# A Mamba block and a linear-attention block in one kernel: one x_proj product, an earlier first decay, FiLM rows inside the loop, 32-row products tile by tile

## The chip, the cores and the metric

One of the eight cores of a Trainium2 chip runs the whole program. The metric is the device time of one execution in microseconds (us). The core has a matrix engine (TensorE, PE in the profile; PEld is its weight load), a vector engine (VectorE, DVE), an activation engine (ScalarE, ACT), a general engine (GpSimd, POOL) and DMA queues, here mostly issued by SyncE (SP). The engines run their own instruction lists and meet only through semaphores: `wait_ge(s["name"], n)` holds an engine, and everything behind it in its list, until the named count is reached.

## The reference

The input x is 32 sequences of 32 steps with 128 features; `cond` is 32 x 256. All data are fp32.

```
shift, scale, gate = split(silu(cond) @ ada_w.T + ada_b)
xn   = layernorm(x) * (1 + scale) + shift
x_in, z = split(xn @ in_proj_w.T)                  # 256 channels each
u    = silu(causal_conv4(x_in) + conv_b)
dt_r, B, C = split(u @ x_proj_w.T, [64, 80])       # 64 + 16 + 16 rows
dt   = softplus(dt_r @ dt_proj_w.T + dt_proj_b)
h_t  = h_{t-1} * exp(dt_t * A) + dt_t * u_t * B_t  # 16 states per channel
y    = (sum over states of h_t * C_t + D * u) * silu(z)
x1   = x + gate * (y @ out_proj_w.T)
q, k, v = projections of layernorm(x1); q softmax over each head's 8 columns,
          k softmax over the 32 steps (masked); y1 = q @ (k.T @ v)
out  = x1 + silu(layernorm(y1) * (1 + film scale) + film shift) @ film_out_W + b
```

FiLM scale and shift are two rows of 128 per sequence, from `cond`.

## The kernel before, in words

Work is cut into two chunks (c = 0, 1) of 16 sequences, 512 tokens, which are four tiles of 128 tokens. The 256 channels are two halves (h = 0, the lead half, and h = 1, the side half) of 128 partitions. Every engine's list is written out by hand, in the order in which it stands in the code; there is no planner. A 128 x 512 fp32 product on TensorE is recorded as two passes; a transpose of 128 columns as one.

**Prologue.** Layernorm and the adaptive scale give xn (L751, L755); `in_proj_x` (L1070) and `in_proj_z` (L1075) follow; ACT and DVE make the convolution (L479, L769) and ACT the silu (L484). Then `project_dt` and `project_bc` (L1082, L1100) multiply the same u by two slices of the x_proj weights, 64 and 32 rows, into two banks; DVE's `first_rows` (L785, L787) copies both to SBUF. `dt_proj` (L1092) and the softplus on ACT (Abs, Exp, Ln at L529 to L537) give dt (L778). `spread_first` (L1116) copies B's first row to all partitions, so that DVE can make the drive of the first state itself (`u_first` L793, `drive_first` L799). SP writes the B and C rows to DRAM (L289) and reads them back spread over the partitions (L298, L308). POOL makes dt * u (L392) and then sets dt at the first step of each sequence to a huge number (`cut_starts`, L399), so that the decay there is 0 and the scan starts anew. `keep_warm` (L1280) issues dummy 128 x 128 products on zeros, two passes each.

**Loop.** 32 steps i: 16 states for each chunk. In each, ACT writes both halves' decays exp(dt * A) (`decay_lead` L551, `decay_side` L566); POOL makes the lead drive (L363, or both halves where i is in `SIDE`, L360); elsewhere the side drive is made transposed by ACT (L577) and turned back by PE (`turn_drive` L1058); DVE scans each half (L811, L815, L819) and multiplies the lead state by C (`weigh`, L827); POOL does so for the side state (`weigh_side`, L371); PE adds the products up in PSUM through an identity product (`sum_states`, L1143, the "sums" below). Chunk 1's prologue runs inside chunk 0's steps, chunk 0's attention inside chunk 1's. PE's order within a step is the two pending sums, then the turn of the next drive, then extras.

**Tail.** Chunk 1's gate (L840), `out_proj` (L1152), layernorm, attention and FiLM. `key_values` (L1233) multiplies 32 x 128 pieces of v and k, one sequence each: a tile holds four sequences in four 32-row groups, `j`. `attend` (L1242) has 32 output rows for each sequence. `turn_spread` (L1206) spreads a column per sequence over its 32 tokens, for k's inverse sums and for the two FiLM factors of chunk 1 (`turn_film`). `head_blocks` (L903) masks the products on DVE. Chunk 0's FiLM is a product on DVE (`film`, L938), a sum on POOL (L416) and a silu on ACT (L634); chunk 1's is done in the token layout (L928, L933).

Of the kernel before, what the change touches and what calls it, by code (L numbers as in the profile page):

```python
# [17 lines left out]
P = 128  # L18
# [7 lines left out]
BCR = 2 * N  # L26
MASKED = -1e30
# [5 lines left out]

LOADS = [(0, 1), (1, 1), (2, 2)] + [(i, 4) for i in range(4, 2 * N, 4)]
# [3 lines left out]
PACK_SSM = [("ident", P), ("in_w", 2 * DI), ("conv_w", HALVES * CONV), ("conv_b", HALVES), ("xp_dt", HALVES * R),  # L38
            ("xp_bc", HALVES * BCR), ("dt_w", DI), ("a_log", HALVES * N),
# [13 lines left out]
def mamba_attention_kernel(nc, x, pack_ada, pack_ssm, pack_att, rows, key_rows, mask_row, mask_tok, film_ob, out):  # L53
# [3 lines left out]
    with ExitStack() as ctx:  # L57
# [38 lines left out]
        xp_dt = ssm("xp_dt").rearrange("p (h r) -> p h r", h=HALVES)  # L96
        xp_bc = ssm("xp_bc").rearrange("p (h r) -> p h r", h=HALVES)
        dt_w = ssm("dt_w")[0:R + 1, :].rearrange("r (h d) -> r h d", h=HALVES)
# [44 lines left out]
        bc_rows = shared("bc_rows", [BCR, CT])  # L143
        dt_r = shared("dt_r", [R + 1, CT])
# [58 lines left out]
        bc_banks = [side_ps, w0]  # L203
        film_banks = [lead_ps[1], lead_ps[0]]
        gate_banks = [side_ps, lead_ps[0]]
        bc_tok_banks = [lead_ps[0], w0]
        film_bank = lead_ps[1][:, 0:2 * B]

# [4 lines left out]
        def parts_of(c):  # L213
# [15 lines left out]
            bc_mm rows_ready bc_T bc_tok_ready dtu_T dtu_tok_ready dtr_mm dtr_ready dt_mm sp_abs sp_exp_ready sp_ready dt_ready  # L229
            dtu_ready b_first u_first starts_cut drive_ready drive_first drive_tok_ready drive_T hc_side decay_ready scan_done hc_ready y_mm0 y_mm1  # L230
# [4 lines left out]
            stat2 aggr2 var2 away2 rstd2 shift2 hat2 hat2_T film_T film_tok_ready kinv_T weights_ready film_scaled fm_ready fh_ready fs_ready fo_mm res_ready""".split()  # L235
        s = {name: sem(name) for name in names}

        def batches(ap):
            return ap.rearrange("p (b t) -> p b t", t=S)

# [37 lines left out]
        def _(sync):  # L278
# [7 lines left out]
            def rows_out(c):  # L286

                sync.wait_ge(s["rows_ready"], c + 1)
                sync.dma_start(bc_dram[c][:, :], bc_rows[c][:, :]).then_inc(bc_out[c], 16)  # L289
                sync.wait_ge(bc_out[c], 16)  # L290
# [40 lines left out]
        def _(gp):  # L331
# [44 lines left out]
            nc.gpsimd.memset(dt_r[0][:, :], 1.0).then_inc(s["cleared"], 1)  # L376
# [36 lines left out]
            def film_shift(c):  # L413
                gp.wait_ge(s["fm_ready"], c + 1)
                gp.wait_ge(s["film_affine"], 3)
# [1029 lines left out]
```

## Time and profile before

| | us |
|---|---|
| median of 3 runs | 183.45 (181.39 to 188.84) |
| the profiled execution | 182.97 |
| its span in the trace | 180.8 |

Engine busy time in that span: PE 158.0 us (87%), DVE 147.3 (81%), POOL 114.5 (63%), ACT 111.0 (61%). The span has four parts: the prologue to the first scan (0 to 31.4 us), the loop (to 143.4), the end of the sums (to 150.4) and chunk 1's tail. 182.97 less 180.8 is 2.17 us around the span. Times below are from the span's start. A busy share is an average over stages: what counts in a stage is which wait ends last there. An "x8" at the end of a row counts instructions, the number in front of it is the time from the start of the first to the end of the last.

### The profile page before, as it was taken

Reading aid. Unit: us, or ns where it says so; the run is one execution under the profiler, and the core shown is the slowest. Engines: PE = TensorE matmul, PEld = TensorE weight load, DVE = VectorE, ACT = ScalarE, POOL = GpSimd, SP = SyncE. Lnnn points to the kernel's source line nnn. Section 1 sums busy time; section 2 is a strip of 40 time slices with the busy share of each in tenths; the row PEclk is TensorE's granted clock in tenths of the full one; section 3 lists DMA queues with packets and bytes.
Section 4 is the critical chain, followed back from the end, with each engine's and each line's share of the span. In section 5 each row is a group of like instructions: output and inputs, shape, how many; then the busy total and the mean of one; then the engine's idle time right before and its main releaser. Section 6 shows DMA issues by size and latency. Waiting matters only on the chain.

```text
span 180.8 us, 2470 instructions
## 1 busy us (share of the span) xinstructions
PE 158.0 (87%) x784; PEld 92.9 (51%) x784; DVE 147.3 (81%) x248; ACT 111.0 (61%) x231; POOL 114.5 (63%) x104
## 2 busy tenths in 40 slices
PE   7999996299986999957579989999877999989993
PEld 7964366244342343423226435446244677669792
DVE  0648838995999996899969999999999639889392
ACT  2037572887759896994757958987889200154601
POOL 3294206999668999699997699999776000160220
PEclk9999999859999999999999999999999999999999
DMA  5810019962190060684049028051000000000003
GB/s 174 327 15 0 0 45 245 429 279 125 47 377 40 2 236 14 233 277 187 0 141 308 16 116 326 27 172 60 0 0 0 4 0 0 2 0 4 4 0 116
DMA packets 5646, 19.65 MB, mean 109 GB/s; under 512 B 687, under 2 KB 2737, under 8 KB 3842
## 3 DMA queue, kind: packets, MB, share of 16 engines
q1 hardware_dynamic: 5250, 18.28, 28.3%
q10 hardware_dynamic: 288, 1.15, 1.7%
q0 software_dynamic: 96, 0.07, 0.4%
q8 instruction: 6, 0.10, 0.2%
q14 instruction: 6, 0.05, 0.1%
HBM read 18.85 MB, written 0.66 MB: 108 GB/s over the span
## 4 chain that ended last, share of the span: by engine, by line
PE 42%; DVE 25%; issue 16%; POOL 12%; ACT 2%; DVEq 0%; POOLq 0%
PE y_ps L1143 9%; DVE lead_ps L811 7%; POOL hc L371 5%; PE lead_ps L1280 5%; DVE hc L827 5%; PE w L1070 4%; PE y_ps L1280 3%; POOL dtu L392 3%; POOL drive L363 2%; DVE side L819 2%; PE side_ps L1058 2%; PE w L1082 2%; PE w L1092 2%; PE w L1233 2%; DVE u L769 2%
## 5 line engine op out<-in xcount | busy, mean ns | idle before, releaser
L1143 PE MATMUL y_ps<-hc,ssm_sb 128*128 128x512 f32 x128 | 62.3, 610 | 5.9 <-POOL hc L371 3.1
L371 POOL TENSOR_TENSOR hc<-side,c_bc 128x512 f32<-128x512 f32 x31 | 39.4, 1272 | 1.8 <-issue 1.8
L1143 PEld LDWEIGHTS y_ps<-hc,ssm_sb 128*128 128x128 f32 x128 | 22.7, 192 | 32.4 <-issue 23.5
L811 DVE TENSOR_TENSOR_SCAN lead_ps<-lead_ps,drive 128x512 f32<-128x512 f32 x32 | 39.0, 1219 | 0.4 <-ACT lead_ps L551 0.4
L363 POOL TENSOR_TENSOR drive<-dtu,b_bc 128x512 f32<-128x512 f32 x23 | 29.3, 1274 | 8.0 <-DVE side L819 4.1
L551 ACT ACTIVATE lead_ps<-dt,a_neg 128x512 f32<-128x512 f32 x32 | 21.9, 684 | 15.7 <-DVE hc L827 12.4
L819 DVE TENSOR_TENSOR_SCAN side<-side,side_ps 128x512 f32<-128x512 f32 x23 | 27.6, 1199 | 4.2 <-PE side_ps L1058 4.2
L577 ACT ACTIVATE drive_tok<-dtu_tok,bc_tok 128x128 f32<-128x128 f32 x92 | 29.1, 388 | 1.5 <-PE side_ps L1058 1.4
L1058 PEld LDWEIGHTS side_ps<-ssm_sb,drive_tok 128*128 128x128 f32 x92 | 10.6, 144 | 26.9 <-DVE side L819 18.2
L1058 PE MATMUL side_ps<-ssm_sb,drive_tok 128*128 128x128 f32 x92 | 15.1, 288 | 9.6 <-DVE side L819 8.3
L345 POOL TENSOR_TENSOR ln_rstd<-ln_var,half_neg 128x4 f32<-128x4 f32 x6 | 6.2, 1034 | 25.0 <-DVE ln_var L736 25.0
L827 DVE TENSOR_TENSOR hc<-lead_ps,c_bc 128x512 f32<-128x512 f32 x32 | 21.3, 667 | 0.1
L360 POOL TENSOR_TENSOR drive<-dtu,b_bc 128x1024 f32<-128x1024 f32 x8 | 18.9, 2360 | 2.0 <-DVE side L819 2.0
L566 ACT ACTIVATE side<-dt,a_neg 128x512 f32<-128x512 f32 x23 | 16.3, 709 | 0.3 <-POOL hc L371 0.3
L815 DVE TENSOR_TENSOR_SCAN side<-side_ps,drive 128x512 f32<-128x512 f32 x9 | 10.8, 1200 | 0.4 <-ACT side_ps L566 0.4
L769 DVE SCALAR_TENSOR_TENSOR u<-w,ssm_sb,u 128x496 f32<-128x496 f32 (+2 forms) x12 | 8.2, 713 | 3.2 <-ACT u L479 3.0
L392 POOL TENSOR_TENSOR dtu<-dt,u 128x512 f32<-128x512 f32 x4 | 5.9, 1463 | 7.8 <-DVE dt L778 7.8
L1280 PE MATMUL lead_ps<-warm_in 128*128 128x128 f32 x48 | 9.3, 369 | 1.0 <-POOL warm_in L374 1.0
L1280 PEld LDWEIGHTS lead_ps<-warm_in 128*128 128x128 f32 x48 | 8.9, 279 | 1.9 <-POOL warm_in L374 1.0
L598 ACT ACTIVATE x1n<-lead_ps,att_sb 128x256 f32<-128x256 f32 x1 | 0.6, 563 | 14.8 <-PE lead_ps L1058 14.8
L1280 PE MATMUL y_ps<-warm_in 128*128 128x128 f32 x76 | 9.4, 276 | 0.0
L1280 PEld LDWEIGHTS y_ps<-warm_in 128*128 128x128 f32 x76 | 8.9, 192 | 0.8 <-issue 0.8
(213 smaller groups left out, 242.1 us busy)
## 6 DMA issues: line engine op xcount, KB each, us to landing
b_bc<-bc_rows_dram SPq DMA_DIRECT2D x7, 1024.0 KB, 6.6
c_bc<-bc_rows_dram SPq DMA_DIRECT2D x7, 1024.0 KB, 4.7
att_sb<-in_pack_att_dram ACTq DMA_DIRECT2D x1, 707.0 KB, 7.1
ssm_sb<-in_pack_ssm_dram SPq DMA_DIRECT2D x1, 566.0 KB, 6.7
x_sb<-in_x_dram SPq DMA_DIRECT2D x2, 256.0 KB, 5.8
c_bc<-bc_rows_dram SPq DMA_DIRECT2D x2, 256.0 KB, 4.4
b_bc<-bc_rows_dram SPq DMA_DIRECT2D x1, 512.0 KB, 5.9
c_bc<-bc_rows_dram SPq DMA_DIRECT2D x1, 512.0 KB, 6.7
```

The costliest lines, as they stand in the source:

```text
L360: tt(drive[:, i % RD, :, :], dtu[c][:, :, :], row.unsqueeze(1).broadcast_to([P, HALVES, CT]), ALU.mult)\
L363: tt(drive[:, i % RD, 0, :], dtu[c][:, 0, :], row, ALU.mult).then_inc(s["drive_ready"], 1)
L371: tt(hc[:, i % RC, 1, :], side[:, i % RH, :], c_bc[:, i // GROUP % RG, i % GROUP, :], ALU.mult)\
L551: A(lead_ps[i % 2][:, :], dt[c][:, 0, :], ACT.Exp, scale=a_neg[:, n:n + 1]).then_inc(s["decay_ready"], 1)
L566: A(to, dt[c][:, 1, :], ACT.Exp, scale=a_neg[:, N + n:N + n + 1]).then_inc(s["decay_ready"], 1)
L577: A(drive_tok[:, k % RT, t, :], dtu_tok[c][:, t, :], ACT.Copy, scale=bc_tok[c][:, t, n:n + 1])\
L811: V.tensor_tensor_scan(to, to, drive[:, i % RD, 0, :], 0.0, ALU.mult, ALU.add).then_inc(s["scan_done"], 1)
L819: V.tensor_tensor_scan(to, to, side_ps[:, :], 0.0, ALU.mult, ALU.add).then_inc(s["scan_done"], 1)
L827: V.tensor_tensor(hc[:, i % RC, 0, :], lead_ps[i % 2][:, :], c_bc[:, i // GROUP % RG, i % GROUP, :], ALU.mult)\
L1058: last = nc.tensor.transpose(bank[:, t * P:(t + 1) * P], src(t), ident)
L1143: mm(y_ps[h][:, :], ident, hc[:, i % RC, h, :], start=(n == 0), stop=(n == N - 1)).then_inc(s[f"y_mm{h}"], 1)
L1280: last = mm(bank[:, 0:P], warm_in[:, :], warm_in[:, :], start=True, stop=True)
```

## The change

- One x_proj product of 96 rows for each half (`project`) and one copy (`first_rows` for chunk 0, `copy_rows` for chunk 1) take the place of two products and two copies. B and C now sit on partitions 64 to 95, so `spread_first` and `turn_bc` use a 32-row tile there.
- The first decays (step 0, both halves) no longer wait for POOL's `cut_starts`: DVE zeroes the first column of each sequence in the two banks, and ACT writes only the other 31 columns. `adaptive(1)` moves from the loop's step 0 to between DVE's first drives.
- `film_factors` moves from behind `dt_proj` to ahead of `in_proj_x(0)`, its DVE constants to behind `adaptive(0)`; `keep_warm` counts change.
- `turn_film` and its ACT copies move from the tail to steps 13 to 16 of the loop. Chunk 0's FiLM becomes 16 ACT silu instructions of 32 columns with scale and bias.
- In the steps of `ORDER`, PE's order within the step changes; in step 15, POOL's `weigh_side` goes ahead of `drive_step`.
- At the loop's end the two `keep_warm` groups go, and `key_values(0)` takes two places (not three) ahead of the pending sums of step 30.
- `key_values` and `attend` go tile by tile over the four places j, and `attend` waits for all four blocks. DVE's `query_sums(1)` goes ahead of `head_blocks(1)`.

```diff
+ORDER = {2: "0T1", 9: "1T0", 10: "1T0"}
+WEIGH_FIRST = (15,)
...
+        first_ps = [y_ps[0], lead_ps[1]]
...
+                if i > 0 and i in WEIGH_FIRST:
+                    weigh_side(i - 1)
                 if i + LEAD < CHUNKS * N:
                     drive_step(i + LEAD)
-                if i > 0:
+                if i > 0 and i not in WEIGH_FIRST:
                     weigh_side(i - 1)
...
             def decay_lead(i):
                 c, n = i // N, i % N
-                if n == 0:
-                    act.wait_ge(s["starts_cut"], HALVES * c + 1)
                 if i == 0:
                     act.wait_ge(s["a_ready"], 1)
-                    act.wait_ge(s["bc_tok_ready"], 1)
+                    act.wait_ge(s["dt_ready"], 1)
+                    act.wait_ge(s["starts_zero"], 1)
+                    A(later(lead_ps[0][:, :]), later(dt[0][:, 0, :]), ACT.Exp, scale=a_neg[:, 0:1]).then_inc(s["decay_ready"], 1)
+                    return
...
+            def film_batches():
+                act.wait_ge(s["film_affine"], 3)
+                act.wait_ge(s["hat2_T"], 1)
+                for b in range(CB_):
+                    cols = slice(b * S, (b + 1) * S)
+                    A(fh[0][:, cols], att_banks[0]["yT"][0][:, cols], ACT.Silu, bias=film_add[:, b:b + 1],
+                      scale=film_mul[:, b:b + 1]).then_inc(s["fs_ready"], 1)
...
-                dve.wait_ge(s["dtr_mm"], 1)
+                dve.wait_ge(s["rows_mm"], 1)
                 dve.wait_ge(s["cleared"], 3)
-                V.tensor_copy(dt_r[0][0:R, :], w0[0:R, :]).then_inc(s["dtr_ready"], 1)
-                dve.wait_ge(s["bc_mm"], 1)
-                V.tensor_copy(bc_rows[0][:, :], bc_banks[0][0:BCR, :]).then_inc(s["rows_ready"], 1)
+                V.tensor_copy(x_rows[0][0:XR, :], w0[0:XR, :]).then_inc(s["rows_ready"], 1)
...
+            def zero_starts():
+                dve.wait_ge(s["gate_ready"], CHUNKS)
+                for bank in (lead_ps[0], side_ps):
+                    V.memset(batches(bank[:, :])[:, :, 0:1], 0.0).then_inc(s["starts_zero"], 1)
...
             adaptive(0)
+            film_constants()
             conv_taps(0)
...
-            film_constants()
-            for h in range(HALVES):
-                u_first(h)
-            for h in range(HALVES):
-                steps_dt(0, h)
-                drive_first(h)
+            zero_starts()
+            u_first(1)
+            u_first(0)
+            steps_dt(0, 0)
+            drive_first(0)
+            adaptive(1)
+            steps_dt(0, 1)
+            drive_first(1)
...
+            query_sums(1)
             head_blocks(1, range(TB))
-            query_sums(1)
             query_inverses(1)
-            film(0)
...
-                for j in places:
-                    rows = slice(j * S, (j + 1) * S)
-                    if j == 3 and c == 0:
-                        pe.wait_ge(s["kv_ready"], 1)
-                    for t in range(TILES):
+                for t in range(TILES):
+                    for j in places:
+                        rows = slice(j * S, (j + 1) * S)
                         last = mm(att_banks[c]["kv"][j][:, t * D:(t + 1) * D], v_sb[c][rows, t, :], k_tok[rows, t, :],
                                   start=True, stop=True, tile_position=(j * S, 0))
...
-                for j in range(TB):
-                    pe.wait_ge(s["kv_ready"], TB * c + max(j + 1, 2))
-                    for t in range(TILES):
+                pe.wait_ge(s["kv_ready"], TB * (c + 1))
+                for t in range(TILES):
+                    for j in range(TB):
...
             in_proj(0)
-            keep_warm(lead_ps[1], 4)
+            film_factors()
+            keep_warm(lead_ps[0], 3)
...
-            project_dt(0, (0,))
-            project_bc(0, (0,))
-            project_dt(0, (1,))
-            project_bc(0, (1,))
-            pe.wait_ge(s["z_ready"], HALVES)
-            keep_warm(y_ps[1], 3)
+            project(0, (0,))
+            project(0, (1,))
             dt_proj(0, (0,))
             spread_first()
             dt_proj(0, (1,))
-            film_factors()
-            turn_bc(0)
             in_proj(1)
-            keep_warm(y_ps[1], 16)
+            pe.wait_ge(s["z_ready"], HALVES)
+            keep_warm(y_ps[1], 10)
+            turn_bc(0)
             turn_dtu(0)
...
+                if c == 1 and n == 14:
+                    key_values(0, (0, 1))
+                for what in ORDER.get(i, "10T"):
...
                 if c == 0 and n == 7:
-                    project_dt(1)
+                    project(1)
                 if c == 0 and n == 8:
                     dt_proj(1)
                 if c == 0 and n == 9:
-                    project_bc(1)
-                if c == 0 and n == 10:
                     turn_bc(1)
+                if c == 0 and n == 13:
+                    turn_film(0)
                 if c == 0 and n == 14:
                     turn_dtu(1)
+                if c == 0 and n == 15:
+                    turn_film(1)
...
-                if c == 1 and n == 14:
-                    key_values(0, (0, 1, 2))
             sum_states(CHUNKS * N - 2, 1)
-            pe.wait_ge(s["hc_ready"], CHUNKS * N - 1)
-            keep_warm(lead_ps[0], 5)
             sum_states(CHUNKS * N - 1, 0)
-            keep_warm(lead_ps[0], 4)
             sum_states(CHUNKS * N - 1, 1)
             out_proj(1)
             key_bias(1)
-            key_values(0, (3,))
+            key_values(0, (2, 3))
...
             turn_k_inv(1)
-            turn_film(0)
             turn_y(0)
-            turn_film(1)
             attend(1)
+            pe.wait_ge(s["weights_ready"], 1)
+            keep_warm(y_ps[0], 8)
             film_out(0)
-            pe.wait_ge(s["weights_ready"], 1)
-            keep_warm(y_ps[0], 14)
             turn_y(1)
```

## Rows read from the trace of the kernel before

**Rows 1.** Chain of waits, prologue: start us, length us, engine, tile, line.

```profile
20.13 0.98 PE side_ps L1100 x2
21.11 0.86 PE y_ps L1280 x6
```

**Rows 2.** Timeline, prologue: start us, length us, engine, line, operation, idle before.

```profile
5.84 2.61 PE L1289 MATMUL w<-cond_s,ada_sb 128*128 128x32 f32 x12
...
20.17 0.68 DVE L785 COPY dt_r<-w 64x512 f32<-64x512 f32 x1 [0.43 <-PE w L1082]
...
26.64 0.63 ACT L537 ACTIVATE sp<-sp 128x512 f32<-128x512 f32 x1
...
30.69 0.69 ACT L551 ACTIVATE lead_ps<-dt,a_neg 128x512 f32<-128x512 f32 x1 [3.25 <-POOL dt L399]
```

**Rows 3.** Stretches: from:to, length, each engine's busy us, granted clock, DMA.

```profile
33.00:35.60 2.60, 0.00 (x0) 0.00 (x0) 2.51 (x4) 2.60 (x8) 2.60 (x2) 0.79 1.05 436
...
38.00:41.30 3.30, 3.30 (x8) 1.75 (x8) 3.30 (x5) 2.41 (x4) 3.30 (x3) 0.50 0.55 231
...
95.00:139.00 44.00, 40.29 (x148) 20.41 (x147) 43.76 (x61) 36.80 (x85) 37.09 (x32) 1.00 0.29 105
```

**Rows 4.** Timeline of DVE in the loop: every idle time over 0.5 us.

```profile
44.16 1.22 DVE L819 TENSOR_TENSOR_SCAN side<-side,side_ps 128x512 f32<-128x512 f32 x1 [1.88 <-PE side_ps L1058]
...
68.83 1.22 DVE L819 TENSOR_TENSOR_SCAN side<-side,side_ps 128x512 f32<-128x512 f32 x1 [1.04 <-PE side_ps L1058]
...
73.02 1.22 DVE L819 TENSOR_TENSOR_SCAN side<-side,side_ps 128x512 f32<-128x512 f32 x1 [1.24 <-PE side_ps L1058]
...
91.81 0.69 DVE L840 TENSOR_TENSOR g<-y_ps,z_s 128x512 f32<-128x512 f32 x1 [1.67 <-PE y_ps L1143]
```

**Rows 5.** Timeline of POOL in the loop, steps 12 to 15.

```profile
74.38 1.27 POOL L363 TENSOR_TENSOR drive<-dtu,b_bc 128x512 f32<-128x512 f32 x1 [1.68 <-PE y_ps L1143]
...
86.08 2.36 POOL L360 TENSOR_TENSOR drive<-dtu,b_bc 128x1024 f32<-128x1024 f32 x1
88.39 1.27 POOL L371 TENSOR_TENSOR hc<-side,c_bc 128x512 f32<-128x512 f32 x1
```

**Rows 6.** Timeline of PE in the loop, step 9.

```profile
68.66 1.91 PE L1100 MATMUL w<-u,ssm_sb 128*32 128x512 f32 x4
```

**Rows 7.** Timeline at the end of the loop, PE and DVE.

```profile
139.60 2.26 PE L1233 MATMUL w<-k_tok,v_sb 32*128 32x128 f32 x24
...
142.66 0.69 DVE L834 TENSOR_TENSOR hc<-side,c_bc 128x512 f32<-128x512 f32 x1
...
144.47 1.28 PE L1280 MATMUL lead_ps<-warm_in 128*128 128x128 f32 x10
...
147.33 1.02 PE L1143 MATMUL y_ps<-hc,ssm_sb 128*128 128x512 f32 x2
...
150.41 0.69 DVE L845 TENSOR_TENSOR x<-lead_ps,gate_tok 128x512 f32<-128x512 f32 x1
```

**Rows 8.** Timeline of the tail, PE and DVE.

```profile
163.11 0.27 PE L1233 MATMUL w<-k_tok,v_sb 32*128 32x128 f32 x1
...
163.11 0.27 PE L1233 MATMUL y_ps<-k_tok,v_sb 32*128 32x128 f32 x1
...
163.60 0.69 DVE L903 TENSOR_TENSOR kv<-y_ps,att_sb 128x512 f32<-128x512 f32 x1 [0.31 <-PE y_ps L1233]
...
166.00 0.68 DVE L889 TENSOR_REDUCE q_sum<-q_exp 128x64 f32<-128x512 f32 x1
...
166.57 1.06 PE L1206 MATMUL lead_ps<-ssm_sb,film_mul 128*32 128x128 f32 x32
...
169.04 2.44 PE L1242 MATMUL y_ps<-kv,q_cm 128*32 128x128 f32 x32
...
171.51 0.69 DVE L917 TENSOR_TENSOR y<-y_ps,k_soft 128x512 f32<-128x512 f32 x1 [1.98 <-PE y_ps L1242]
```

**Rows 9.** Groups by line and shape, ACT: count, busy us, mean ns.

```profile
L645 ACT ACTIVATE a_exp<-ssm_sb 128x32 f32<-128x32 f32 x1 | 0.2, 229 | 0.0
```

More of the change, by code:

```diff
@@ L26 @@
 BCR = 2 * N
+XR = R + BCR
 MASKED = -1e30
@@ L239, in batches, with later @@
             return ap.rearrange("p (b t) -> p b t", t=S)
+        def later(ap):
+            return batches(ap)[:, :, 1:S]
         def over_steps(ap):
@@ L555, in decay_side @@
                 c, n = i // N, i % N
-                if n == 0:
+                if i == 0:
+                    act.wait_ge(s["dt_ready"], HALVES)
+                    act.wait_ge(s["starts_zero"], HALVES)
+                    A(later(side_ps[:, :]), later(dt[0][:, 1, :]), ACT.Exp, scale=a_neg[:, N:N + 1]).then_inc(s["decay_ready"], 1)
+                    return
+                if i == 1 or n == 0:
                     act.wait_ge(s["starts_cut"], HALVES * (c + 1))
                 if i in SIDE:
-                    if i:
-                        act.wait_ge(s["scan_done"], HALVES * i)
+                    act.wait_ge(s["scan_done"], HALVES * i)
                     to = side_ps[:, :]
@@ L686, in _ @@
                     copy_bc_tok(1)
+                if c == 0 and n == 14:
+                    copy_film_tok(0)
                 if c == 0 and n == 15:
                     copy_dtu_tok(1)
+                if c == 1 and n == 0:
+                    copy_film_tok(1)
                 if c == 1 and n == 6:
@@ L997, in _ @@
                         weigh(i)
-                if i == 0:
-                    adaptive(1)
                 if i < CHUNKS * N - 1:
@@ L1061, in in_proj @@
             def in_proj(c):
+                if c:
+                    pe.wait_ge(s["rows_ready"], c)
                 turn(w0, lambda t: ln0["hat"][c][:, t, :], s["hat0_T"], s["hat0"], TILES * c)
@@ L1256, in film_out @@
                 for count, p, tiles, _, _ in parts_of(c):
-                    pe.wait_ge(s["fs_ready"], count)
+                    pe.wait_ge(s["fs_ready"], CB_ * 1 + p + 1 if c else CB_)
                     for t in tiles:
@@ L1315, in _ @@
                 c, n = i // N, i % N
-                if i > 1:
-                    sum_states(i - 2, 1)
-                if i > 0:
-                    sum_states(i - 1, 0)
-                if i + 1 < CHUNKS * N and i + 1 not in SIDE:
-                    turn_drive(i + 1)
+                if c == 1 and n == 14:
+                    key_values(0, (0, 1))
+                for what in ORDER.get(i, "10T"):
+                    if what == "1" and i > 1:
+                        sum_states(i - 2, 1)
+                    if what == "0" and i > 0:
+                        sum_states(i - 1, 0)
+                    if what == "T" and i + 1 < CHUNKS * N and i + 1 not in SIDE:
+                        turn_drive(i + 1)
                 if n in (3, 4):
```

131 lines of the change are left out of this document (56 added, 75 removed).

## The prediction

> **What bounds the kernel now.** I read the chain of waits first, then the timeline of each engine where the chain runs, then the stretches for the granted clock.
>
> In the prologue the chain runs through PE: the second 32-row product, then warm-up passes that only fill a wait, stand between u and `dt_proj` [rows 1]. Behind `dt_proj` it is the softplus and then a wait of ACT: the first decay starts at 30.69, 3.42 us after the last Ln ended at 27.27 (26.64 + 0.63), because POOL must first cut dt's starts [rows 2]. The first scan follows the decay, at about 31.4.
>
> In the loop DVE is the bound: it is busy 43.76 of 44.00 us from 95 to 139 [rows 3]. Over the whole loop it idles over half a microsecond only four times, 1.88, 1.04, 1.24 and 1.67 us, 5.83 together, and each time PE is named [rows 4]. Whatever the change does to PE, ACT or POOL in the loop can win no more than these four. POOL is nearly a second bound in the middle: its wait of 1.68 us at step 12 is for DVE's scans, so it follows DVE there [rows 5].
>
> At the loop's end the bound is PE. DVE has the last state weighed at 143.35 (142.66 + 0.69), yet the last sum ends at 148.35 (147.33 + 1.02) [rows 7]: behind lie 24 key passes of 2.26 us, sums that they held up, and 18 warm-up passes. In the tail DVE and PE alternate; the last wait is DVE's, 1.98 us for `attend`, which PE starts only at 169.04 after the FiLM turns [rows 8].
>
> **Prologue.** `film_factors` adds eight passes ahead of `in_proj_x(0)`, and one warm-up product, two passes, goes. Passes of this shape took 2.61 / 12 = 0.22 us there [rows 2], so six more are 1.3 us on the path; if PE were faster by then, about half of it, if the wait for xn hid some, down to 0. I take 1.3, the row being of the same shape three microseconds earlier. DVE's constants lie in its wait for the convolution and cost nothing; without that cover, four small instructions, under 0.9. Behind u the path loses the second 32-row product, 0.98, and the warm-up, 0.86 [rows 1], and gains the copy of 0.68 [rows 2], which ran beside that product before, and 0.2 of waits between engines. So `dt_proj` starts 1.3 + 0.68 + 0.2 - 0.98 - 0.86 = 0.3 later than before, and the last Ln ends at about 27.6.
>
> Then comes the gain. By 27.6 DVE has made both u products, the first dt and the first drive; it still has `adaptive(1)`, the second dt and the second drive, three passes of 0.68 [rows 2]: the first scan starts at 27.6 + 2.0 = 29.6 instead of 31.4. The decay no longer asks POOL and is done by then. **1.8 us won.** POOL's second dt * u starts with the second dt, so it is earlier too. What is late next is the second step's side scan, which needs those products turned by PE; it moves with them. SP's write of the B and C rows and all first loads behind it in SP's queue start with the copy's end, 0.3 later than before; the first weighing comes 2 us behind the first scan, so they stay hidden, and cost that 0.3 if not. Bounds: 0 (the decays wait for something else as long) to 3.1 (no shift by the film passes). The zeroing of two columns is two small memsets in a wait of DVE; without it, 0.3.
>
> **The four idle times.** The first (1.88) is a drive turn behind `in_proj_x(1)` and two sums at half clock. In step 2 the turn goes ahead of one of the sums: 0.86, as a sum is two passes of 0.43, what remains of 1.02 without its latency [rows 7]. The ends are 0 and 1.88; I take **0.9**. The second and third are turns behind two sums and the 32-row product of chunk 1, 1.91 us on PE [rows 6]. That product is gone, and in steps 9 and 10 the turn goes ahead of a sum. Both waits should vanish, **2.3**; POOL allows it, since it waited 1.68 in the same place and shorter ones beside it. The ends are 0 (if POOL or ACT is the bound as soon as DVE moves) and 2.3. The fourth is the gate behind POOL's weighing at 88.39, which stands behind a drive of 2.36 that now follows it [rows 5]: the sum for the gate can run 2.3 earlier. But `turn_film(1)`, 1.06 [rows 8], now lies ahead of it on PE, and DVE itself arrives earlier. I take 1.1 of the 1.67; the ends are 0 and 1.67. `turn_film(0)` and the two ACT copies lie beside a bound DVE and cost nothing; if PE has no room, 1.06. `out_proj(0)` now waits for the second FiLM copy, which ACT makes a step earlier: nothing.
>
> **The end of the loop.** The two key places are 16 passes and stand ahead of the sums, where PE waited for DVE's scan; the last drive turn keeps its time. After it come only sums, five of 0.86 where the states are ready: the last state is ready at 143.35 in the old time, so the last sum ends at about 144.3 instead of 148.35 [rows 7]. **4.0 us won**; the gate, `out_proj` and the residual at 150.41 follow at the same distances. The lower end is the warm-up's own time, ten passes of 1.28 and eight of about 1.0, so 2.3.
>
> Warm-up passes are there for PE's clock, so the removal is weighed. The only stretch of the trace at half clock follows a gap: from 33.0 to 35.6 PE did nothing, the mean granted clock was 0.79 and from 38.0 to 41.3 it was 0.50, 1.2 of 2.4 GHz [rows 3]. After the change PE's longest gap in this part is about 2 us, between the key products and an `attend` that now waits for all four blocks, and dense work lies on both sides. I charge nothing; if the clock fell there, the 1.1 us of `attend`, by the pace of the turned columns [rows 8], would double, and so would the products behind it; the bound is this part's whole 4.0. The Trainium skill's TensorE: Matmul & The Clock Gate (Part 1: The HAM clock gate) says that the throttled clock is the default and activity releases it. By that rule taking filler away is a risk, and this part would give nothing; the trace agrees in its one gap.
>
> **The tail.** `attend` had 32 passes in 2.44 us, place by place; `turn_spread` has 32 of the same shape with j innermost in 1.06 [rows 8]. So four column groups run side by side, and `attend` goes to 1.1; if not, it stays at 2.44. For `key_values` two row groups start in the same 0.01 us where one place follows the other [rows 8], so j innermost should bring all four blocks by about 163.5. DVE was free at 163.29 (163.60 less its wait); it now does the sums, 0.68, and four blocks at 0.65: 166.6. `turn_k_inv` and `turn_y(0)` are done by then, no FiLM turn stands in between, and the weights are ready while `attend` runs, so its reader starts at 167.7 instead of 171.51. **3.8 us won**; the ends are 0.1 (all products place by place: +1.35 for each `attend`, +1 for the keys) and 3.8. Chunk 0's FiLM, 16 ACT instructions of at most 0.23 [rows 9], 3.7 us, starts after the table load near 166.3 and ends at 170; PE needs it only ahead of chunk 1's turn near 172. At 0.35 each it would be late.
>
> **Sum.** 1.8 + 0.9 + 2.3 + 1.1 + 4.0 + 3.8 = 13.9. From the profiled execution, 182.97, that leaves **169 us**; the median of the runs is 0.5 above it, which I don't add.
>
> **Rivals.** (a) *The loop gives nothing*: POOL or ACT takes over where DVE's waits go, so 0.9 + 2.3 + 1.1 are lost: 173.3. For it: POOL is dense behind step 12; against it, its own waits name DVE. Chance 0.17. (b) *Tiles run one after another*: 3.7 lost, 172.7. Against it the two shapes above. 0.08. (c) *The prologue eats its gain* by the film passes on a slow PE and a later first load: 1.8 and a further 1.5 lost, 172.3. 0.10. (d) *Slower than before*: the clock falls in the prologue's gap, where 20 warm-up passes stand for 32, and stays at half through the loop. PE is busy 40.29 of 44 us at full clock from 95 to 139 [rows 3]; at half it would need up to 36 more there. It takes (13.9 + 3.7) / 36, half of that stretch, to be 2% slower; all of it gives 205. Against it: after the gap of 33 to 35.6 the clock was back by 42 under the same load. 0.03. (e) *The edits don't reach the path*: the 18 passes fill a wait for something else, and the moved turns too, so the end and the tail give half: 173. 0.07. The forecast keeps 0.55.
>
> **Numbers.** The cases (a), (b), (c), (e) reach 173.3 and two together 176.5; the open prices upward (full 1.88 and 1.67, no shift in the prologue) reach 166. So 165.5 to 176 leaves out about 2 in 10. 2%, 3.7 us, is about what a measurement can tell from no change. Faster by it means below 179.8: all but (d) and a heap of losses, 0.91. Within it 0.06, slower 0.03.
>
> **What would show it.** First scan near 29.6; no DVE idle time over 0.6 us in steps 10 and 11; the last sum within 1 us of the last weighing; `attend` near 1.1 us; the granted clock 1.00 outside one gap near 33. It is wrong if the scans' spacing grows, if POOL has no waits while DVE gets new ones, or if `film_out(0)` holds up chunk 1's turn.

## The result and the profile after

The changed kernel takes 171.67 us, the median of four runs (171.17 to 174.9), against 184.6 for the kernel before in the same set. The ratio is 0.940, 95% interval 0.927 to 0.953. A second set gave 171.9 and a ratio of 0.952 (0.944 to 0.961), which is on record as unclear and not as faster. The ratios leave out disturbed runs, those of the kernel before from 185.7 us up and the one of 174.9. The forecast was 169.0 in 165.5 to 176.0: the sign and the range held, and 2.7 us of the gain were missing.

The profiled execution went from 182.97 to 171.63 us. Six marks on DVE divide it. They are the starts of the first scan, the last weighing, the residual behind the gate, the product behind chunk 0's `attend`, the one behind chunk 1's, and the last residual. The table gives the first mark and the lengths between marks, in us, for every kernel that was traced (worked out from the starts of those six instructions), with the profiled execution's own time:

| kernel | first scan | loop | to residual | to attend 0 | to attend 1 | to last residual | run |
|---|---|---|---|---|---|---|---|
| before | 31.42 | 111.24 | 7.75 | 6.33 | 14.77 | 6.55 | 182.97 |
| changed | 29.61 | 107.88 | 3.92 | 7.75 | 10.84 | 7.05 | 171.63 |
| changed again | 29.64 | 107.95 | 3.92 | 7.75 | 10.85 | 7.04 | 171.73 |
| first tail gap filled | 29.48 | 107.97 | 3.92 | 6.44 | 10.85 | 8.37 | 171.61 |
| attend by place | 29.93 | 107.22 | 3.92 | 10.29 | 12.12 | 6.13 | 174.12 |
| loop-end warm-up | 27.92 | 107.90 | 5.36 | 7.76 | 13.16 | 7.04 | 173.72 |
| old order of turns | 27.98 | 109.52 | 3.92 | 6.49 | 13.60 | 7.05 | 173.14 |
| late weighing | 32.70 | 108.46 | 3.93 | 7.75 | 13.43 | 7.02 | 177.88 |
| no first warm-up | 29.79 | 108.54 | 3.92 | 7.75 | 10.87 | 7.04 | 172.49 |
| turn first | 29.76 | 107.96 | 3.92 | 7.76 | 10.83 | 6.95 | 171.98 |
| decays wait | 29.85 | 108.38 | 3.92 | 7.63 | 13.94 | 7.04 | 175.34 |
| both tail gaps filled | 29.76 | 107.26 | 3.92 | 6.45 | 10.84 | 7.04 | 169.86 |
| the same, early table | 29.23 | 108.61 | 3.92 | 6.45 | 10.84 | 6.15 | 169.78 |
| prologue filled too | 30.41 | 108.06 | 3.91 | 6.45 | 10.85 | 6.14 | 170.39 |

Of the 11.34 us, the prologue gave 1.81, the loop 3.36, the loop's end 3.83 and chunk 1's attention 3.93. The part around chunk 0's `attend` lost 1.42, FiLM lost 0.50, and 0.33 lies outside the marks.

The timeline of the changed kernel's prologue (start us, length us, engine, line, operation, idle before and its releaser), which answers [rows 1, 2]:

```profile
9.09 1.76 PE L1279 MATMUL lead_ps<-cond_s,att_sb 128*128 128x32 f32 x8
...
12.08 3.62 PE L1090 MATMUL w<-xn,ssm_sb 128*128 128x512 f32 x4
...
29.00 0.69 DVE L816 TENSOR_TENSOR drive<-lead_ps,dt 128x512 f32<-128x512 f32 x1
29.61 1.22 DVE L835 TENSOR_TENSOR_SCAN lead_ps<-lead_ps,drive 128x512 f32<-128x512 f32 x1
```

The scan follows DVE's own drive without a wait. `in_proj_x` is at half pace (3.62 for four passes). DVE's idle times in the loop, with the sums and the weighing ahead of the last, timeline, which answer [rows 4]:

```profile
41.27 1.22 DVE L843 TENSOR_TENSOR_SCAN side<-side,side_ps 128x512 f32<-128x512 f32 x1 [1.40 <-ACT lead_ps L553]
...
65.09 1.22 DVE L843 TENSOR_TENSOR_SCAN side<-side,side_ps 128x512 f32<-128x512 f32 x1 [0.18 <-PE side_ps L1076]
...
68.45 1.22 DVE L843 TENSOR_TENSOR_SCAN side<-side,side_ps 128x512 f32<-128x512 f32 x1 [0.42 <-PE side_ps L1076]
...
84.55 1.98 PE L1154 MATMUL y_ps<-hc,ssm_sb 128*128 128x512 f32 x4
84.90 0.67 DVE L851 TENSOR_TENSOR hc<-lead_ps,c_bc 128x512 f32<-128x512 f32 x1
...
86.64 0.69 DVE L864 TENSOR_TENSOR g<-y_ps,z_s 128x512 f32<-128x512 f32 x1 [1.07 <-PE y_ps L1154]
```

The four waits of 1.88, 1.04, 1.24 and 1.67 are now 1.40, 0.18, 0.42 and 1.07. (The first is put down to ACT, but it is PE's turn of that drive that ended last, at 41.16.) That is 2.76 of the loop's 3.36 us. Most of the other 0.60 is `adaptive(1)`, which stood in the loop and now runs ahead of the first scan; the kernel before, timeline:

```profile
34.23 0.67 DVE L751 TENSOR_TENSOR xn<-w,ln_mul 128x512 f32<-128x512 f32 x1
```

The loop's end and the tail, timeline, which answer [rows 7, 8]:

```profile
138.23 1.12 PE L1154 MATMUL y_ps<-hc,ssm_sb 128*128 128x512 f32 x2 [0.30 <-DVE hc L858]
...
141.41 0.69 DVE L869 TENSOR_TENSOR x<-lead_ps,gate_tok 128x512 f32<-128x512 f32 x1
...
145.68 1.93 PE L1254 MATMUL w<-kv,q_cm 128*32 128x128 f32 x32 [2.40 <-DVE kv L927]
...
149.16 0.68 DVE L945 TENSOR_TENSOR y<-w,q_inv 128x512 f32<-128x512 f32 x1
...
158.23 1.28 ACT L643 ACT_TABLE_LOAD   x1 [0.92 <-PE w L1076]
158.79 1.08 PE L1254 MATMUL y_ps<-kv,q_cm 128*32 128x128 f32 x32 [0.64 <-DVE kv L927]
159.53 4.42 ACT L643 ACTIVATE xn<-w,film_add,film_mul 128x32 f32<-128x32 f32 x16
160.00 0.69 DVE L941 TENSOR_TENSOR y<-y_ps,k_soft 128x512 f32<-128x512 f32 x1
164.00 1.16 PE L1271 MATMUL w<-att_sb,xn 128*128 128x128 f32 x8 [2.00 <-ACT xn L643]
165.00 0.38 PE L1076 MATMUL lead_ps<-ssm_sb,ln_hat 128*128 128x128 f32 x2
```

The last sum ends at 139.35 instead of 148.35. PE's gap of 2.40 us ahead of the first `attend` is new, and no warm-up work was taken out there. The kernel before, timeline, started the first places of that `attend` as their blocks came, right behind the token bias; now all 32 passes wait for the last block:

```profile
152.21 1.53 PE L1242 MATMUL w<-kv,q_cm 128*32 128x128 f32 x16
154.00 1.66 PE L1242 MATMUL w<-kv,q_cm 128*32 128x128 f32 x16 [0.26 <-DVE kv L903]
```

The two `attend`s of the changed kernel have the same 32 passes, but the first takes 1.93 us and the second 1.08. The stretches, which answer [rows 3], say why (from:to, length, busy us of PE, PEld, DVE, ACT, POOL, granted clock, DMA share, GB/s):

```profile
9.00:15.50 6.50, 6.50 (x20) 4.43 (x21) 3.35 (x10) 1.83 (x2) 6.33 (x7) 0.50 0.10 11
...
33.00:39.50 6.50, 5.63 (x10) 2.24 (x9) 6.50 (x7) 5.55 (x12) 6.50 (x5) 0.50 0.89 345
...
145.70:148.50 2.80, 2.80 (x36) 2.18 (x36) 0.90 (x4) 0.23 (x1) 0.00 (x0) 0.50 0.00 0
149.00:169.00 20.00, 14.67 (x168) 11.55 (x167) 15.86 (x47) 11.16 (x31) 3.91 (x6) 1.00 0.10 28
```

At 0.50, which is 1.2 of 2.4 GHz, PE runs through the first `attend` and the turns and bias behind it. The kernel before had no such stretch behind 42 us in its trace.

### The profile page after: what moved, and what is told of

The parts are those of the page before. It is cut to its first block, busy times and chain, and to the rows that moved or that the text cites. A ratio compares the mean times of both kernels' runs of the same rounds, so it can differ in the third digit from the quotient of the medians.

```text
span 169.8 us, 2388 instructions
## 1 busy us (share of the span) xinstructions
PE 144.9 (85%) x734; PEld 82.7 (49%) x734; DVE 145.9 (86%) x248; ACT 113.5 (67%) x245; POOL 112.7 (66%) x103
## 4 chain that ended last, share of the span: by engine, by line
DVE 31%; PE 26%; issue 17%; ACT 11%; POOL 9%; DMA 4%; DVEq 0%; SPq 0%; POOLq 0%; ACTq 0%
DVE lead_ps L835 8%; DVE hc L851 7%; PE y_ps L1154 5%; DMA ssm_sb<-in_pack_ssm_dram 4%; PE w L1090 4%; POOL hc L379 3%; POOL drive L368 3%; ACT xn L643 3%; PE w L1113 2%; DVE side L843 2%; POOL dtu L400 2%; DVE u L784 2%; PE side_ps L1076 2%; PE w L1076 2%; DVE ln_stats L744 2%
## 5 line engine op out<-in xcount | busy, mean ns | idle before, releaser
L1154 PEld LDWEIGHTS y_ps<-hc,ssm_sb 128*128 128x128 f32 x128 | 22.6, 191 | 29.2 <-issue 21.9
L583 ACT ACTIVATE drive_tok<-dtu_tok,bc_tok 128x128 f32<-128x128 f32 x92 | 29.2, 389 | 1.5 <-PE side_ps L1076 1.4
L843 DVE TENSOR_TENSOR_SCAN side<-side,side_ps 128x512 f32<-128x512 f32 x23 | 27.6, 1201 | 2.0 <-ACT lead_ps L553 1.4
L553 ACT ACTIVATE lead_ps<-dt,a_neg 128x512 f32<-128x512 f32 x31 | 21.2, 684 | 10.9 <-DVE hc L851 10.9
L400 POOL TENSOR_TENSOR dtu<-dt,u 128x512 f32<-128x512 f32 x4 | 5.1, 1273 | 5.8 <-DVE dt L793 5.8
L572 ACT ACTIVATE side_ps<-dt,a_neg 128x512 f32<-128x512 f32 x8 | 5.5, 685 | 3.0 <-DVE side L843 3.0
L1292 PE MATMUL lead_ps<-warm_in 128*128 128x128 f32 x28 | 6.5, 424 | 1.0 <-POOL warm_in L382 1.0
L1090 PE MATMUL w<-xn,ssm_sb 128*128 128x512 f32 x8 | 7.2, 1054 | 0.0
L482 ACT ACTIVATE u<-w,ssm_sb 128x512 f32<-128x512 f32 x4 | 3.1, 778 | 5.8 <-PE w L1090 5.8
```

Of the source, the lines that this page charges most:

```text
L553: A(lead_ps[i % 2][:, :], dt[c][:, 0, :], ACT.Exp, scale=a_neg[:, n:n + 1]).then_inc(s["decay_ready"], 1)
L572: A(to, dt[c][:, 1, :], ACT.Exp, scale=a_neg[:, N + n:N + n + 1]).then_inc(s["decay_ready"], 1)
L583: A(drive_tok[:, k % RT, t, :], dtu_tok[c][:, t, :], ACT.Copy, scale=bc_tok[c][:, t, n:n + 1])\
L843: V.tensor_tensor_scan(to, to, side_ps[:, :], 0.0, ALU.mult, ALU.add).then_inc(s["scan_done"], 1)
L1090: mm(bank[:, :], in_w[:, h, :], xn[c][:, :], start=True, stop=True).then_inc(s["x_mm"], 1)
L1154: mm(y_ps[h][:, :], ident, hc[:, i % RC, h, :], start=(n == 0), stop=(n == N - 1)).then_inc(s[f"y_mm{h}"], 1)
```

## The experiments

Two theories run through them. **Clock**: the granted clock falls in or behind PE gaps that the kernel before did not have, and that is where the missing gain went. **Waits**: it went into new waits in the order of the work, whatever the clock. Since the prologue's clock also changed from run to run, every kernel is read by its own stretches in the table.

**Filling the gap ahead of chunk 0's attend.**

```
             token_bias(1, 1)
+            keep_warm(y_ps[1], 10)
             attend(0)
```

> Ten warm-up products into a free bank between the second token bias and attend of chunk 0, where the changed kernel's PE idles 2.40 us (143.28 to 145.68). Theory: the granted clock falls to 0.50 at 145.7 because of that gap. Then it stays 1.00 through 150, attend takes 1.1 instead of 1.93 us, the turns and the bias behind it half, DVE's product behind attend (149.16 in the changed kernel) starts near 147.7, and the run is 1.4 shorter, 170.2. Rival 1: the clock falls for what the 32-row products are, not for the gap: still 0.50 behind 145.7, 149.2 and 171.6. Rival 2: the clock stays up, but the path there is DVE's: attend is 1.1 long and 149.16 hardly moves.

Timeline and then stretches of this kernel:

```profile
145.65 1.08 PE L1254 MATMUL w<-kv,q_cm 128*32 128x128 f32 x32
...
162.65 2.07 PE L1271 MATMUL w<-att_sb,xn 128*128 128x128 f32 x8 [1.99 <-ACT xn L643]
```

```profile
145.70:148.50 2.80, 2.80 (x39) 1.68 (x40) 2.00 (x6) 0.56 (x1) 0.00 (x0) 1.00 0.02 6
...
162.70:166.00 3.30, 3.30 (x15) 3.30 (x16) 1.17 (x3) 0.77 (x2) 0.00 (x0) 0.50 0.00 0
```

Both rivals fall at the place itself: the clock stays at 1.00, `attend` takes 1.08, and the stretch is 1.31 shorter. The total did not move, which the theory had not foreseen. The clock fell behind the next gap instead, 1.99 us ahead of the FiLM product, and the last stretch grew by 1.32. In the changed kernel the same gap of 2.00 us had left the clock alone, as it did in the seven other traces that have both gaps open.

**Both gaps filled**: the line above, and `keep_warm(y_ps[0], 15)` for 8 ahead of the FiLM product.

> Both gaps of the tail are filled: ten warm-up products between the token bias and attend of chunk 0, and fifteen instead of eight ahead of the FiLM product of chunk 0. With the first gap alone filled, the clock stayed up there (attend 1.08, 1.35 won) and fell at 162.5, behind a PE gap of 1.99 us that had not hurt before. Theory: with no gap over 1 us left, the clock stays at 1.00 from the residual to the end; residual to attended of chunk 0 6.44, to attended of chunk 1 10.85, to the last residual 7.05, so 1.35 less than the changed kernel: about 170.2. Rival: the clock falls once in the tail whatever stands there, and the time is that of the changed kernel, 171.6.

Stretches of this kernel:

```profile
141.00:150.00 9.00, 9.00 (x88) 6.74 (x89) 7.97 (x28) 0.56 (x1) 1.46 (x4) 1.00 0.01 3
150.00:166.00 16.00, 13.31 (x172) 11.18 (x170) 13.19 (x36) 11.16 (x31) 3.46 (x4) 1.00 0.06 17
```

The clock is 1.00 throughout, and the three stretches are 6.45, 10.84 and 7.04, as the clock theory gave them. The median is 169.86, ratio 0.939 (0.936 to 0.942), against 171.9 and 0.952 (0.944 to 0.961) for the unaltered kernel in the same set; the intervals do not meet, and the slowest of its four runs (170.31) is below the fastest of the other's (171.7). In the traces 1.30 of the 1.87 us between the two lies in the tail. The loop's 0.69 does not come from this edit, since the code up to there is the same; its stretch at half clock lay 1 to 1.5 us earlier.

**The unaltered changed kernel again.**

> The changed kernel once more, unaltered, as the measure for the others of this set. Theory: what differed between the runs so far is where the granted clock falls, in the prologue (first scan at 27.9 or 29.5 to 29.9) and in the tail (0 to 2.9 us between the last residual of the loop and attend of chunk 1). So its stretches that lie at full clock repeat within 0.1: last weighing to the gate's residual 3.92, attend of chunk 1 to the last residual 7.05; its time lies between 170 and 174. Rival: the changed kernel always falls in the same places, and 171.6 repeats within 0.3.

The rival held for the profiled run: the clock fell in the same three places and every length agrees within 0.1. One of its four runs took 173.85 at a mean clock of 0.93 instead of 0.95, so the places are not the kernel's alone.

**The order of the 32-row products in attend**: the loops over t and j change places.

> attend goes place by place again (j outermost), nothing else. Theory: four column groups run side by side only with j innermost. attend of chunk 1 goes from 1.08 back to about 2.44 us, that of chunk 0 from 1.93 to between 3.3 and 4.3 at the clock it has there, and the run is 2.7 to 3.7 longer, 174.4 to 175.3. Rival: the order of the products makes no difference and attend was shorter for its clock or its wait: 1.08 stays, 171.6.

```profile
145.35 4.46 PE L1254 MATMUL w<-kv,q_cm 128*32 128x128 f32 x32 [2.40 <-DVE kv L927]
...
161.01 2.43 PE L1254 MATMUL y_ps<-kv,q_cm 128*32 128x128 f32 x32 [0.65 <-DVE kv L927]
```

The theory held (timeline above): 2.43 at full clock place by place, 1.08 tile by tile, and 4.46 at half clock. The stretches that end with the two `attend`s grow by 2.54 and 1.28, 3.8 together. The run is only 2.49 longer, as the FiLM product is no longer late (6.13 in the last stretch) and the loop was 0.66 shorter.

**The loop-end warm-up put back.**

```
             sum_states(CHUNKS * N - 2, 1)
+            pe.wait_ge(s["hc_ready"], CHUNKS * N - 1)
+            keep_warm(lead_ps[0], 5)
             sum_states(CHUNKS * N - 1, 0)
+            keep_warm(lead_ps[0], 4)
             sum_states(CHUNKS * N - 1, 1)
```

> The five and four warm-up products at the loop's end are put back, with the wait for the last weighing ahead of them. Theory: they were on the path, so the last sum ends 2.0 to 2.3 us later than 139.35, about 141.5, and the run is as much longer, 173.8. Rival 1: they only filled a wait for the gate and the residual: less than 0.5 later. Rival 2: their work also keeps PE's clock up in front of attend, so part of it (up to 1.4) comes back there: the granted clock behind it is over 0.9 and the run is about 172.5.

```profile
135.25 1.28 PE L1292 MATMUL lead_ps<-warm_in 128*128 128x128 f32 x10
...
141.18 0.69 DVE L869 TENSOR_TENSOR x<-lead_ps,gate_tok 128x512 f32<-128x512 f32 x1
```

They were on the path (timeline above), for 1.44 us of the way to the residual and not 2.0 to 2.3: part of their 2.33 (1.28 for the ten passes, 1.05 for the eight) lies in PE's wait for DVE's last weighing. By subtraction that leaves 2.39 of the loop end's 3.83 for the moved key products, which were not tried alone. The warm-up does not keep the clock up either, in this one trace: it fell at 143.9, in the gap ahead of `attend`, and stayed down to 154.1, which cost chunk 1's attention 2.32.

This run also shows a second prologue. The granted clock was 1.00 from 9 to 15.5, `in_proj_x` took 1.96 us instead of 3.62, and the first scan came at 27.92:

```profile
11.22 1.96 PE L1090 MATMUL w<-xn,ssm_sb 128*128 128x512 f32 x4 [0.60 <-DVE xn L770]
```

**The old order of turns in steps 2, 9 and 10**: `ORDER = {}`.

> The turn stands behind both sums again in steps 2, 9 and 10, all else as changed. Theory: a turn that is ahead of a sum comes 0.86 us earlier, and DVE waits for it. So the side scan at 41.27 comes 0.86 later, those of steps 11 and 12 up to 0.86 more each, and the last weighing (137.49) is 0.9 to 2.6 later, as is the run: 172.5 to 174.2. Rival: DVE's waits there went because the 32-row product of chunk 1 and its own earlier arrival changed, or POOL takes the time back: less than 0.4 later at 137.49.

DVE's waits in that kernel, timeline:

```profile
40.44 1.22 DVE L843 TENSOR_TENSOR_SCAN side<-side,side_ps 128x512 f32<-128x512 f32 x1 [2.21 <-PE side_ps L1076]
...
65.11 1.22 DVE L843 TENSOR_TENSOR_SCAN side<-side,side_ps 128x512 f32<-128x512 f32 x1 [1.04 <-PE side_ps L1076]
...
68.47 1.22 DVE L843 TENSOR_TENSOR_SCAN side<-side,side_ps 128x512 f32<-128x512 f32 x1 [0.41 <-PE side_ps L1076]
```

The theory held for two of the three. Against the run above, which has the same prologue, the loop is 1.62 longer: 0.77 in the wait of step 3 (1.44 there), 0.86 in that of step 10. Absolute times hid this: 137.49 and 137.50 for the last weighing, because the prologue had been 1.63 faster. The third wait, 0.42, is the same with either order.

**The weighing of step 15 behind the drive**: `WEIGH_FIRST = ()`.

> POOL's weighing of step 15 stands behind the drive of 2.36 us again, all else as changed. Measured by the stretch from the first scan of the chunk's step 12 to that of step 17, 17.08 us in the changed kernel (70.17 to 87.25). Theory: the gate waits for that weighing's sum, so the weighing's place is worth part of 2.36: the stretch is 0.6 to 1.2 longer and the gate's wait (1.07) as much. Rival: the FiLM turn of 1.06 us ahead of the sums on PE is what the gate waits for: under 0.2 longer.

```profile
90.33 0.69 DVE L864 TENSOR_TENSOR g<-y_ps,z_s 128x512 f32<-128x512 f32 x1 [1.69 <-PE y_ps L1154]
```

The gate's wait (timeline above) goes from 1.07 to 1.69, and the stretch from the scan of step 12 to that of step 17 (73.25 to 90.94) from 17.08 to 17.69: the theory, at its lower end. Most of what makes the run 177.88 us lies where the clock was 0.50: from 8.4 to 15.2 and again from 22 to 32.3, with the first scan at 32.70, and from 148.3 to 158.6, with chunk 1's attention at 13.43.

**The first two decays wait for POOL again.**

```
-                    act.wait_ge(s["dt_ready"], 1)
+                    act.wait_ge(s["starts_cut"], 1)
```

and the same for the second decay (`HALVES` for 1).

> The first two decays wait again for POOL to cut the starts, as before, all else as changed. In the changed kernel the first decay stands at 27.27, POOL cuts at 28.39 and 30.37, and the scans start at 29.61 and 30.74. By the forecast the first decay's independence is what moved the first scan from 31.42. Theory: the first decay then runs near 28.6 to 29.3, still ahead of DVE's last drive, so the first scan does not move; the second decay runs near 30.5 and the side scan is 0.4 to 0.6 later, and the rest of the prologue's gain is not the decays' but POOL's earlier order and PE's shorter path. Rival: the decays' wait is the gain, and the first scan is 1.0 to 1.8 later against u's first arrival.

```profile
28.84 0.68 ACT L545 ACTIVATE lead_ps<-dt,a_neg 128x496 f32<-128x496 f32 x1 [1.24 <-POOL dt L407]
...
29.24 0.69 DVE L816 TENSOR_TENSOR drive<-lead_ps,dt 128x512 f32<-128x512 f32 x1
29.85 1.22 DVE L835 TENSOR_TENSOR_SCAN lead_ps<-lead_ps,drive 128x512 f32<-128x512 f32 x1
31.48 1.22 DVE L839 TENSOR_TENSOR_SCAN side<-side_ps,drive 128x512 f32<-128x512 f32 x1 [0.41 <-ACT side_ps L561]
```

The theory held (timeline above). The decay is 1.24 late and hidden, the first scan follows DVE's drive, and the side scan waits 0.41, which POOL's drive takes up: the next scan comes 3.35 behind the first against 3.31. The independence of the decays is worth nearly nothing here. What DVE waited for before stands in its own list; the kernel before, timeline:

```profile
11.09 3.41 PE L1070 MATMUL w<-xn,ssm_sb 128*128 128x512 f32 x4
...
25.47 0.62 ACT L537 ACTIVATE sp<-sp 128x512 f32<-128x512 f32 x1
...
25.79 0.23 DVE L952 TENSOR_TENSOR films<-lead_ps,att_sb 128x64 f32<-128x64 f32 x1 [2.94 <-PE lead_ps L1267]
...
27.86 0.68 DVE L778 SCALAR_TENSOR_TENSOR dt<-w,sp 128x512 f32<-128x512 f32 x1
...
31.42 1.23 DVE L811 TENSOR_TENSOR_SCAN lead_ps<-lead_ps,drive 128x512 f32<-128x512 f32 x1 [0.39 <-ACT lead_ps L551]
```

The decay held up the scan by 0.39 only. The FiLM factors, for which DVE idled 2.94 us, stood ahead of the first dt. Its Ln was done at 26.09 (25.47 + 0.62), and DVE reached the dt only at 27.86; in the changed kernel the Ln ends at 26.18 and the dt starts at 26.21. That the factors left this place in DVE's list fits the other 1.4; it was not tried alone.

**The prologue's first warm-up left out**: `keep_warm(lead_ps[0], 3)` ahead of `in_proj_x(0)` goes.

> The three warm-up products ahead of in_proj of chunk 0 are left out. With the same code there, the runs so far show two prologues: in two of them PE kept its clock through 9 to 16 us and the first scan came at 27.92 and 27.98, in three the clock read 0.50 there and it came at 29.48, 29.61 and 29.93. Theory: these products are on the path only at half clock (1.63 us, xn ready near 11.0). So the first scan comes near 28.5 if the clock is 0.50 there, and stays at 27.9 if it is 1.00. Rival: without them the clock stays at 0.50 for longer, and the first scan is at 29.6 or later.

The theory failed, and the rival holds by its time alone. `in_proj_x` starts 0.62 earlier, at 11.46, and takes 3.75, and the first scan came at 29.79. But the clock was down from 10 to 17 instead of 9 to 16, so no longer than before, and later by a microsecond. One trace does not separate this from the 29.2 to 29.9 of most traces with the products.

**The turn ahead of the FiLM product**: `turn_y(1)` and `film_out(0)` change places.

> The turn of chunk 1's normalised y goes ahead of the FiLM product of chunk 0 on PE. Measured from DVE's product behind attend of chunk 1 to the last residual, 7.05 us in the changed kernel (160.00 to 167.05). Theory: the FiLM product (164.00 to 165.00) held up a turn whose data were ready at 164.53, so 0.3 to 0.5 is won. Rival: the product now stands in front of the output product of chunk 1 instead, and nothing is won or up to 0.3 lost. A fall of the granted clock in that stretch would hide either, and would show there.

```profile
164.11 0.50 PE L1076 MATMUL lead_ps<-ssm_sb,ln_hat 128*128 128x128 f32 x2 [1.88 <-DVE ln_hat L957]
...
164.97 1.06 PE L1271 MATMUL w<-att_sb,xn 128*128 128x128 f32 x8
...
166.09 0.61 PE L1271 MATMUL w<-att_sb,fh 128*128 128x128 f32 x4
```

Nearly the rival: the turn starts about 1.1 earlier, counted from `attend`, but the FiLM product now lies ahead of the output product at 166.09 (timeline above), and 0.10 is won. The order was not the fault; the product was late.

**The silus' table loaded early**, in the kernel with both gaps filled (eleven products in the second):

```
             copy_q(1)
+            nc.scalar.preload_act_table_set("silu_and_others")
             film_batches()
```

> As the kernel with both gaps filled, eleven products in the second, and ACT's table for the FiLM silus is loaded ahead of its wait for the turned columns. Theory: the load (1.28 us at 158.23 in the changed kernel) hides in the wait for the turn, the sixteen silus end 0.9 earlier, the FiLM product of chunk 0 no longer holds up chunk 1's turn, and attended of chunk 1 to the last residual falls from 7.05 to about 6.4: 169.6 in all. Rival: putting the turn ahead won only 0.1 there, so what follows it is bound by ACT and DVE: 6.9, 170.1.

```profile
156.38 1.28 ACT L732 ACT_TABLE_LOAD   x1
...
157.67 4.43 ACT L643 ACTIVATE xn<-w,film_add,film_mul 128x32 f32<-128x32 f32 x16
...
162.15 1.16 PE L1272 MATMUL w<-att_sb,xn 128*128 128x128 f32 x8 [0.43 <-ACT xn L643]
...
163.15 0.38 PE L1077 MATMUL lead_ps<-ssm_sb,ln_hat 128*128 128x128 f32 x2
```

The theory held: the load follows the copy at once, the product ends (163.31) before the last of chunk 1's data are ready (163.57), and the last stretch is 6.15 instead of 7.04. The median is 169.27, ratio 0.935 (0.929 to 0.941): faster than the changed kernel's 171.9 in the same set, with every run below its fastest. It is the lowest median here, but its interval overlaps that of the kernel with both gaps filled, and its loop was 1.35 longer in the traces; the 0.89 of the last stretch is what the edit won.

**The prologue's gaps filled too**, on top of the last one: four products ahead of the first turn, six and five around `turn_dtu(0)`.

> As the last one, and the prologue's PE gaps filled too: four products ahead of the first turn (gap of 1.06 to 1.79 us near 7), six and five around the turn of dt * u (gaps of 1.75 and 1.58 at 28.7 and 31.1), ahead of the two stretches at 0.50. Theory: with the gaps filled the clock stays up; the first scan comes at 27.9 or a little later, the stretch at 0.50 near 33 to 40 goes, and with it most of DVE's wait of 1.40 at 41.27: 2 to 3 us less than without, 167 to 168. Rival 1: the clock falls there for the weight of other work (33 to 39 has no gap), so only the first scan gains: 168.5. Rival 2: the products are in the way of the turns, and the first or second scan comes later: 170.5 or more.

Stretches of this kernel:

```profile
21.50:27.50 6.00, 6.00 (x14) 3.10 (x14) 1.99 (x6) 2.85 (x5) 0.00 (x0) 0.50 0.56 180
...
41.50:166.00 124.50, 113.69 (x635) 63.45 (x633) 118.16 (x185) 91.13 (x206) 89.08 (x75) 1.00 0.26 95
```

The theory failed. The clock held through 9 to 16 us, but fell at 21, across `dt_proj`, and the first scan came at 30.41; it fell again from 38 to 41.5. The edit did not close every gap: 1.07 us is left at 7.4, and one of 2.23 us opened at 34.6, ahead of the second fall. So this run doesn't show what a prologue without gaps would do. No total was won: 169.73 against 169.27.

## Why the prediction was right or wrong

- **Prologue, 1.8 forecast, 1.81 found: the time is right, the credit is not.** The forecast worked out 29.6 from DVE's own list behind the softplus, and the list ran so: the last Ln ends at 27.36 (27.6 forecast), the first drive at 27.70, and `adaptive(1)`, the second dt and the second drive follow. But it credited the decay that no longer asks POOL, and that is worth at most the 0.39 that the scan waited for it before. The rest is DVE's earlier dt. The film passes took the 0.22 us each of their row (1.76 for eight), a half-clock price; at full clock they took 0.98. The text also called 38 to 41.3 the only stretch at half clock in the trace before. Its `in_proj_x` took 3.41 us at 11.09, and the same four passes took 1.96 at a granted clock of 1.00 in the kernel with the loop-end warm-up: by that pace the prologue before was at half clock too, though its stretch reads 1.00. So 1.81 compares like with like, and 27.92, 3.5 earlier than before, does not. With the same PE code the first scan goes with the clock: 27.92 and 27.98 where it did not fall ahead of it, 29.2 to 29.9 where it was down for 6.8 us, 32.70 where it was down for 17.
- **First wait, 0.9 forecast, 0.48 found** (1.88 to 1.40). The old order costs 0.77. `in_proj_x(1)` at half clock is still ahead of the turn. `adaptive(1)`, which left the loop, gave it about 0.6 that the forecast charged to the prologue and did not credit here.
- **Second and third wait, 2.3 forecast, 1.68 found.** 0.18 and 0.42 stay. The old order costs 0.86 in step 10 and nothing in step 11. `turn_bc(1)` stands ahead of that turn on PE and has 8 passes of 1.07 us where it had 4 of 0.43; whether it is the 0.42 was not tried. The forecast did not cost that operation.
- **Gate, 1.1 forecast, 0.60 found.** The weighing's place is worth 0.62. The 1.07 that is left is the time of one sum: DVE weighs the chunk's last lead state from 84.90 to 85.57, PE's sum of it takes 1.02 [rows 7], and the gate starts at 86.64. That wait reads 1.07 to 1.09 in every other trace but that of the late weighing, 1.69. PE's FiLM turn was over by then (83.54, 1.08 us). So only about 0.6 was there to be won; the forecast's open end of 1.67 left that sum out.
- **Loop's end, 4.0 forecast, 3.83 found.** The sum is right, the parts are not: the warm-up was priced at 2.3 and is worth 1.44 when put back, and the rest, 2.39, falls to the moved key products by subtraction.
- **The step that failed: "I charge nothing" for the clock.** The gap that the text named, 2 us between the key products and an `attend` that waits for all four blocks, was 2.40. The clock fell in or behind it in the changed kernel and in all eight other traces with the gap left open, at 143.9 to 148.3, and in none of the four with it filled; only in the old-order kernel did it fall late enough to spare `attend`. Filling it gives back 1.30 here; with a longer fall, chunk 1's attention lost up to 3.1 more. The rule cited there, from the Trainium skill's TensorE: Matmul & The Clock Gate (Part 1: The HAM clock gate), is that activity releases the throttled clock, and the forecast read it as the loop's end giving nothing. The traces agree on the risk and not on the place: 3.83 was won where the filler went, and filler 5 us later, in a gap that the merged wait of `attend` opened, wins back 1.3. An `attend` that starts with the blocks that are ready was not tried.
- **Tail, 3.8 forecast, 3.93 found**, and `attend` at 1.08 for 1.1. Right. The order in `attend` is worth 1.28 of it; the key products tile by tile and the turns that moved away were not tried alone.
- **FiLM, charged nothing, 0.50 lost.** The text said that at 0.35 us each the silus would be late. At 0.276 each (4.42 / 16; the nearest row had 0.229 [rows 9]) they were, also because the table load waited for the turn: it came at 158.23, and the silus ended at 163.95, 3.95 behind the start of `attend`'s reader, where the forecast had 2.3. This is the named sign that `film_out(0)` would hold up chunk 1's turn.

The shortfall of 2.56 against the sum of 13.9 is 1.42 around chunk 0's `attend` (1.30 of it the clock's), 1.54 from the loop's four waits and 0.50 from FiLM, less 0.60 that the loop gained beside those waits and 0.30 from the rest.

## What to carry to other kernels

Before taking warm-up work out, or making a group of products wait for all of its inputs, look for the PE gaps that result, and read the granted clock behind each. Here one gap filled won 1.31 at its place, but in the one trace of that kernel the clock fell behind the next gap and nothing was won; with both filled the 1.3 stayed. Compare kernels by the lengths between marks, with the granted clock of each stretch beside them, since a prologue 1.6 us faster hid a loop 1.6 us slower here. Price what stands ahead in the list of the engine that waits before crediting the wait's named releaser.

## What was not expected of the hardware

With the same PE code up to the loop, the clock in the prologue fell at 8 to 10 us in nine of eleven traces and not in two; in three of the nine it fell a second time, at 22 to 24. The falls ahead of the last residual lasted from 3.4 to 10.2 us. The tail's second gap, of 1.9 to 2.0 us, was open in nine traces, and the clock fell behind it in one, that in which it had not fallen at the gap before. What decides between them stays open. With both of the tail's gaps filled, three kernels of three had no fall there before the last residual. With products in the prologue's gaps, in one trace, the clock held through 9 to 16 and fell at 21; two of the eleven traces without them held through 9 to 16 as well, so it isn't shown that the products did it.
